# Weight loads without an in-flight limit, and every second early piece on the scalar engine's DMA queue

**Profile.** The page is one execution under the profiler, slowest core; times in us unless marked ns, Lnnn a source line. Parts: engine busy times, 40 slices in busy tenths (PEclk is TensorE's granted clock), DMA queues, the critical chain, the costliest instruction groups (busy, mean ns, idle before and its releaser), DMA issues.

```text
span 68.4 us, 844 instructions; the slowest of 8 cores (60.4 to 68.4 us)
## 1 busy us (share of the span) xinstructions
PE 53.1 (78%) x301; PEld 43.1 (63%) x301; DVE 35.5 (52%) x62; ACT 34.7 (51%) x60; POOL 10.4 (15%) x14
## 2 busy tenths in 40 slices
PE   3969099979699996998834799938019999999950
PEld 3940076637452884987714699927018999999930
DVE  4042185440584797792727799712039447863120
ACT  5330465250949674865168697550076769353220
POOL 4017381000000005000000588600000000000000
PEclk9999999999999999999999999999955559999999
DMA  0995999999989979989886989999840000000004
GB/s 0 186 147 159 339 315 292 254 261 300 403 201 342 235 120 324 247 170 170 192 309 249 312 224 248 255 259 256 334 199 31 5 0 0 0 0 0 0 16 137
DMA packets 5316, 12.81 MB, mean 187 GB/s; under 512 B 800, under 2 KB 1200, under 8 KB 5312
## 3 DMA queue, kind: packets, MB, share of 16 engines
q1 hardware_dynamic: 4864, 11.42, 58.3%
q0 software_dynamic: 448, 1.34, 10.1%
HBM read 12.50 MB, written 0.26 MB: 187 GB/s over the span
## 4 chain that ended last, share of the span: by engine, by line
DMA 50%; PE 21%; issue 18%; POOLq 2%; SPq 2%; ACT 2%; POOL 1%
DMA w_raw<-gu 35%; DMA l_l_b_raw<-l_l_b,index 15%; PE banks L851 9%; PE banks L672 5%; PE banks L724 3%; POOLq L129 2%; PE banks L710 1%; PE banks L717 1%; POOL down_b_raw L340 1%; ACT x_raw L365 1%; PE banks L835 1%; SPq L320 1%; SPq L323 1%; ACT out_nat L365 1%; SPq L322 1%
## 5 line engine op out<-in xcount | busy, mean ns | idle before, releaser
L481 DVE TENSOR_TENSOR w_hl<-w_raw,w_hl 128x512 fp32r<-128x512 f32 (+2 forms) x23 | 21.3, 933 | 11.6 <-ACT w_hl L365 11.5
L365 ACT ACTIVATE w_hl<-w_raw 128x512 fp32r<-128x512 f32 (+2 forms) x23 | 19.0, 825 | 12.1 <-DMA w_raw<-gu 7.8
L628 PE MATMUL banks<-w_hl,x_hl 128*128 128x512 f32 (+1 forms) x36 | 10.5, 420 | 2.8 <-ACT w_hl L365 2.8
L628 PEld LDWEIGHTS banks<-w_hl,x_hl 128*128 128x128 f32 x36 | 7.0, 216 | 7.2 <-issue 3.4
L647 PE MATMUL banks<-w_raw,x_raw 128*128 128x512 f32 x12 | 7.0, 698 | 1.2 <-DMA w_raw<-gu 1.2
L851 PE MATMUL banks<-w_hl,x_hl 128*128 128x256 f32 x48 | 7.6, 292 | 0.0
L724 PE MATMUL banks<-warm 128*128 128x256 f32 x26 | 6.6, 412 | 1.2 <-DVE warm L531 1.2
L628 PE MATMUL banks<-w_hl,act_hl 128*128 128x256 f32 x40 | 6.1, 290 | 0.7 <-ACT w_hl L365 0.7
L724 PEld LDWEIGHTS banks<-warm 128*128 128x128 f32 x26 | 5.6, 307 | 1.2 <-DVE warm L531 1.2
L851 PEld LDWEIGHTS banks<-w_hl,x_hl 128*128 128x128 f32 x48 | 6.4, 190 | 0.0
L628 PEld LDWEIGHTS banks<-w_hl,act_hl 128*128 128x128 f32 x40 | 5.1, 189 | 1.1 <-ACT w_hl L365 1.1
(11 more groups left out here) (83 smaller groups left out, 64.8 us busy)
## 6 DMA issues: line engine op xcount, KB each, us to landing
w_raw<-down_pairs SPq DMA_DIRECT2D x5, 512.0 KB, 7.8
w_raw<-gu SPq DMA_DIRECT2D x8, 256.0 KB, 6.4
w_raw<-gu SPq DMA_DIRECT2D x4, 512.0 KB, 6.7
w_raw<-gu SPq DMA_DIRECT2D x4, 352.0 KB, 4.9
w_raw<-l_w SPq DMA_DIRECT2D x4, 256.0 KB, 5.9
w_raw<-l_w SPq DMA_DIRECT2D x2, 512.0 KB, 8.3
x_raw<-x_t SPq DMA_DIRECT2D x1, 256.0 KB, 3.3
l_b_raw<-l_b SPq DMA_DIRECT2D x1, 256.0 KB, 6.5
```

The costliest lines, as they stand in the source:

```text
L365: return nc.scalar.activation(dst, src, ACT.Copy)
L481: return nc.vector.tensor_tensor(dst, src, hi.bitcast(F32), ALU.subtract)
L628: mm(dst, x[rows, part, tile(k)], weights(0, i, cols), stop=True, start=(first and i == 0 and part == 0), skip_group_check=True)
```

**Starting point.**

| what | value |
|---|---|
| time, median of 3 runs | 70.3 us (70.06 to 70.69) |
| span of the profiled execution's slowest core, core 4 | 68.4 us |
| spans of the other cores | 60.4 to 67.9 us |
| PE / DVE / ACT busy on core 4 | 53.1 / 35.5 / 34.7 us |
| bytes read from HBM by core 4 | 12.50 MB |
| time of weight and other plain transfers (queue q1) | 58.3% of 16 engines' span |
| time of gathers (queue q0) | 10.1% of 16 engines' span |

**Task.**

```python
# x: (8, 128, 512) float32; one adapter index per sequence and layer
x = x + L0(x)     # gate, up: 512 -> 1376, down: 1376 -> 512, each with a rank-16 adapter (x0.5)
                  #   act = silu(gate) * up; down = act @ W_down.T + 0.5 * (act @ A.T) @ B.T
x = x + L1(x)     # (x @ B_sel.T) @ A_sel.T, rank 16
x = x + L2(x)     # x @ W.T + 0.5 * (x @ A_sel) @ B.T, rank 32
x = x + L3(x)     # x @ W.T + bias + (x @ A_sel.T) @ B_sel.T, rank 16
```

**Modification.** Two things change. The wait for earlier pieces to land is removed, so that a piece is issued as soon as the queue comes to it (and, for pieces 18 to 27, as soon as its place is free). And pieces 1, 3, 5, 7, 9, 11, 13, 15 and 17 are issued by ScalarE on its own DMA queue, all nine at its start, ahead of its first activation; SP issues the even ones up to 16, and all from 18 on.

```diff
+ON_ACT = [n for n in range(1, FIRST_L2, 2) if n not in OVER]
...
-IN_FLIGHT_COLS = 3 * 1024
...
-def landed_before(n):
-
-    m = n - 1
-    while m >= 0 and sum(PIECE_COLS[m:n + 1]) <= IN_FLIGHT_COLS:
-        m -= 1
-    return m
...
             def piece(n):
-                if landed_before(n) >= 0:
-
-                    sp.wait_ge(w_landed[landed_before(n)], 16)
                 if n in OVER:
...
                     sp.dma_start(b_raw["l2_b"][:, :], l2_b).then_inc(l2_b_landed, 16)
-                piece(n)
+                if n not in ON_ACT:
+                    piece(n)
...
+            for n in ON_ACT:
+                nc.scalar.dma_start(raw_piece(n), piece_source(n)).then_inc(w_landed[n], 16)
             act.wait_ge(scratch_zeroed, 1)
             nc.scalar.activation(scratch[:, :], scratch[:, :], ACT.Silu)
             act.wait_ge(x_landed, 16)
```

**Predicted.** The prediction took the kernel as bound by transfers up to about 50 us, then by compute. Its sum was 70.3 - 0.5 (piece 18 earlier) + 1.3 (slower gather) = 71.1 us, 8 times in 10 between 68.2 and 74.0.

**Outcome.** The kernel now needs 3.8% less time.

The changed kernel takes 67.71 us (median of 4 runs, 67.05 to 68.58) against 70.3 us before. The ratio is 0.962, with a 95% interval of 0.953 to 0.972: it is faster, where slower was forecast. The ratio is taken from the fast runs alone; the run of 68.58 us counts as slow.

A forecast was written before the change was run, and what follows sets the result against it.

The forecast's parts named there:

- The path: Chain of waits from piece 18's landing at 38.15 us through the gather of l3_l1_b, 10.00 us, then compute from 49.90 us.
- the opening sentence: Whole kernel: up to about 50 us of the span it is bound by its transfers.
- The gain at piece 18: DMA engines between 5 and 51 us: about 4% idle to win, so piece 18 lands 0.5 us earlier.
- The gather of l3_l1_b: Behind piece 18: the gather, 10.00 us, loses the room the limit left in the queue and takes 1.3 us more.
- The first gather: At the start: 8.2 us before, it meets two full queues and may take up to 4 us more; not summed.
- The compute behind the gather: From 49.90 us to the end: compute keeps its order and length.
- The loss at the start: Nine issues push ScalarE's copy of x from 4.04 to about 6 us; stall caught up before 38 us, nothing summed.
- the loads before piece 19: Weight loads ahead of piece 19: they no longer depend on ScalarE's pace, even if it stalls; no size given.
- The rival named in the prediction: Two queues per DMA engine overlap packets, bytes 5% sooner, piece 18 and gather 2 us earlier: 68.3 us; no own chance.

**Why the prediction was wrong.**

The kernel after took 67.71 us against 70.3 us before, where 71.1 us was forecast. The main cause is that piece 18 of the weights landed sooner once the in-flight limit was gone, so that the gather of l3_l1_b, which waits for it, started sooner and was no longer waited for. The gathers behind piece 18 started at 32.4 us on the slowest core where it had been 38.4, and by the median of the cores at 32.4 where it had been 36.6. Two runs show the two halves. With the limit alone taken away the kernel took 66.47 us against 70.18 beside it, and piece 18 landed at 33.4 us on its slowest core in place of 38. With the limit kept and only those gathers started two pieces earlier it took 66.45 us against 69.41, though its transfers ended about as late as before (48.6 against 49.1 us; "ended" is where a core has moved 12.2 MB, by the median of the cores).

1. **The path was read rightly.** The prediction took the end from piece 18's landing, the gather of l3_l1_b (10.00 us) and the compute behind it. The run with the gathers started earlier confirms that path. It also shows that the opening sentence, by which the kernel is bound by its transfers up to 50 us, was too broad: the time fell by 3.0 us with the transfers as late as before.

2. **The gain at piece 18 was put at 0.5 us; it was about 6 on the slowest cores, and 4.2 by the median of the cores.** This is the step that failed. The prediction read the busy digits of the DMA row, mostly 9, as transfers with about 4% of idle time to win. The row also has a 5 and a 6, and from 5 to 48 us the share was 0.93. More than that, a busy DMA engine wasn't one at its best rate. The stretch from 20 to 30 us on the slowest core, before and with the limit alone taken away (length, then busy us with instructions in brackets of PE, PEld, DVE, ACT, POOL; granted clock, DMA share, GB/s):

```profile
20.00:30.00 10.00, 9.42 (x45) 7.04 (x44) 7.39 (x9) 7.11 (x10) 0.94 (x1) 1.00 0.94 244
```

```profile
20.00:30.00 10.00, 9.72 (x46) 7.64 (x47) 8.34 (x12) 7.70 (x13) 1.41 (x1) 1.00 0.98 330
```

   The share rose by 4% and the rate by 35%; part of this may be that other pieces, with longer rows, were under way. Over the whole kernel the transfers were over at 49.1 us before and at 43.0 us without the limit. The synchronous engine's waits for landings don't tell of it by themselves: it stood 31.3 us in them before (18.9, 8.9, 2.4 and 1.1 us), but still 19.0 us with the limit doubled to 3 MB, where the whole gain was there.

3. **The gather of l3_l1_b was to take 1.3 us more, and did, but it cost nothing.** By the median of the cores it took 9.85 us after against 8.50 before; the slowest cores alone, core 0 with 8.7 us after and core 4 with 10.00 before, show the opposite. As it started sooner, it had landed at about 43 us, and ScalarE came for it at 47.84 us. Other gathers got slower too: on the slowest core that of gu_b took 11.2 us after against 9.3, and with the limit alone taken away that of down_b took 11.1 us against 8.4, and TensorE waited 5.1 us for what hung on it. The first gather, for which up to 4 us more were feared, took 8.6 us against 8.2. So the mechanism exists, but its term doesn't belong in the sum.

4. **The compute behind the gather didn't keep its length.** The prediction said that it would. The wait of 3.8 us left TensorE idle, and behind it the granted clock stood at 0.50 (1.2 GHz) from 50 to 56 us; after the change it was 1.00 (2.4 GHz) there. From ScalarE's second copy into x_raw to the first matmul with the rows of l3_l1_b it was 3.4 us before (52.71 to 56.07) and 2.2 us after (50.48 to 52.67): 1.2 us, paid for the wait a second time. Counted from the first matmul behind the wait it is 5.0 us before (from 51.06) and 3.1 us after (from 49.56), 1.9 us. The Trainium skill, TensorE: Matmul & The Clock Gate, "HAM oscillation — how this bites in real kernels", has it that a wait for a transfer lets the clock fall so that the work behind it starts slow. The granted clock of this trace agrees, 0.50 against 1.00.

5. **The loss at the start was seen and put at nothing; it cost about 1.2 us.** The prediction had ScalarE's copy of x at about 6 us (it was 8.21) and said that a stall would be made up by 38 us. Most of it was, but not all. TensorE was busy 9.1 us of the first 20, against 15.0. From 20 us to the end it then worked 42.3 of 45.2 us on the slowest core, up to 24 us at half clock, where with the limit alone taken away it worked 36.2 of 44.6 us, so it made up most of the lost 6 us in time in which it would have stood idle. What was left: with the limit gone and no second queue the kernel took 66.47 us, against 67.71 us for the change; the two were timed on different chips, but their ranges (65.69 to 66.88, 67.05 to 68.58) don't meet. On one chip, with the limit kept for the synchronous engine's pieces and the same nine on the second queue, it took 67.76 us beside that 66.47. The cause is not the time that ScalarE spends on issuing. With five late pieces alone on the second queue TensorE was busy the same 9.3 us of the first 20 and the time was 70.91 us (69.20 at the lowest); with three early pieces there it was 13.9 us and 66.33 us. Late pieces on a second queue take the engines' time from the early ones on the first.

   The prediction also said that the loads before piece 19 no longer depend on ScalarE's pace. Piece 18 does depend on TensorE's: it is written over piece 8, and the synchronous engine stood 19.3 us in one wait for TensorE to have used that one, and issued piece 18 only at 28.31 us. These waits after the change (us in total, times, longest):

```profile
SPq L308 <- PE banks L638: 21.4, 2, 19.3
```

6. **The rival named in the prediction had the right outcome by the wrong mechanism.** It gave 68.3 us, from two queues whose packets overlap. With one queue and no limit the kernel was faster still, 66.47 us, and moved 330 GB/s. With a second queue that frees no piece from the limit (three early pieces) it took 69.68 us against 69.35 beside it, and transfers were over at 49.3 us against 49.1. The second queue brought nothing of the gain in time, though with it piece 18 came 2.0 us sooner than with the limit alone taken away (32.4 against 34.4 us by the median of the cores).

The sum as measured, on the slowest cores' spans (core 4 before, core 0 after): the matmuls of down end 2.1 us later (47.4 to 49.5 us); from there to the first matmul with the rows of l3_l1_b it takes 3.2 us and not 8.7, a gain of 5.5 us, made mostly of the vanished wait and of the full clock; the rest is 0.3 us longer. The whole is 3.1 us, against spans of 68.4 and 65.2 us.

Open is why transfers run faster when more of them are outstanding. The limit was 1.5 MB, and 3 MB gave all that no limit gave (66.07 us). Of the 6.1 us by which transfers ended sooner without the limit, the time in which packets were under way fell from 44.4 to 41.1 us per DMA engine (weights and gathers together), and the remainder is less idle time. Why fewer packets took long wasn't tried.

**What to carry to other kernels.**

A DMA row full of nines doesn't say that nothing is to be won: compare the GB/s beside it, and try a deeper limit. Before lifting a limit on a whole stream, look for the one transfer that the end hangs on and what it waits for: moving one wait by two pieces gave here 3.0 us by the medians, nearly the 3.7 us of lifting the limit. A second queue was no second road here: late pieces on it held up the early ones on the first, and with them the pieces that are written over those, so it should hold only what is needed next. And compare like with like: where the slowest core before and after are different ones, take the median of the cores beside them before saying that a single transfer got faster.

**What the runs showed of the hardware.**

The mean time of a 4,096-byte packet of weights, taken from the trace's records as the median of the cores, was 207 ns with the limit of 1.5 MB (207 ns also with the gathers started earlier, 202 ns with three pieces on a second queue) and 193 ns at double depth and without a limit; packets of 2,816 bytes took 155 and 142 ns. The typical packet did not change: the middle one of 4,096 bytes took 159 ns in all of these kernels, and that of 2,816 bytes 112 ns. What fell with more transfers outstanding is the share of long ones: 95 in 100 packets of 4,096 bytes took up to 469 ns before, 381 ns without a limit and 367 ns at double depth.

A wait near the end cost more than its length. Before the change, behind the wait for the gather of l3_l1_b, the granted clock fell to 0.50 on the six cores that waited 1.1 to 3.8 us; on the core that waited 1.0 us and on the one that didn't wait it stayed at 1.00 from 42 to 56 us. Most cores of the two kernels have one or two stretches at half clock ahead of the end. On the slowest core before it is from 50 to 56 us, where the work is a chain of small matmuls, and on that of the kernel after from 18 to 24 us, where TensorE had stood idle from 14.6 to 19.1 us.
